# Indirect scatters and gathers of an expert layer, each piece waiting for the landing of the one in front

## The diff under test

A ring SW with a single place is added, which all scatters and gathers of all batches take; a piece gives it back when both of its transfers have landed. The planner thus starts a piece only after the planned landing of the one in front, and the program waits for that landing on GpSimd's queue ahead of each piece. Four costs in the planner's table change as well: rstd 1500 to 2000 ns, scatter and gather 2500 to 2230 ns with 1500 in place of 2000 ns to landing, down 670 to 750 ns. Buffers, transfers and arithmetic are the same.

```diff
-    TK, FC = Ring("TK", 2), Ring("FC", 1)
+    TK, FC, SW = Ring("TK", 2), Ring("FC", 1), Ring("SW", 1)
...
-            s = add("rstd", [("pool", 1500, "rstd")], dict(v=[s["stats"]]), b=b, of="mv")
+            s = add("rstd", [("pool", 2000, "rstd")], dict(v=[s["stats"]]), b=b, of="mv")
...
-            s = add("rstd", [("pool", 1500, "rstd")], dict(v=[s["squares"]]), b=b, of="ss")
+            s = add("rstd", [("pool", 2000, "rstd")], dict(v=[s["squares"]]), b=b, of="ss")
...
-            placed = [add("scatter", [("pool", 2500, "")], dict(slots=slots, y=r2, zero=zeroed), b=b, i=i, xn=xn,
-                          dmas=lambda s: [("y_out%s" % b, 2, 2000)])["dma"] for i in range(NT)]
+            placed = []
+            for i in range(NT):
+                s = add("scatter", [("pool", 2230, "")], dict(slots=slots, y=r2, zero=zeroed), dict(sw=SW), b=b, i=i, xn=xn,
+                        dmas=lambda s: [("y_out%s" % b, 2, 1500)])
+                s.use["sw"].give(s["dma"])
+                placed.append(s["dma"])
...
-                down = add("down", [("pe", 670, "down_mm")], dict(src=[s["gated"]], before=[down["down_mm"]] if t % GROUP else []),
+                down = add("down", [("pe", 750, "down_mm")], dict(src=[s["gated"]], before=[down["down_mm"]] if t % GROUP else []),
...
-                    s = add("gather", [("pool", 2500, "")], dict(rows=rows_out, slots=slots), dict(pt=PT) if pt is None else {}, b=b, c=c, i=i, pt=pt,
-                            dmas=lambda s, c=c: [("g_in%s_%s" % (b, c), 2, 2000)])
+                    s = add("gather", [("pool", 2230, "")], dict(rows=rows_out, slots=slots), dict(pt=PT, sw=SW) if pt is None else dict(sw=SW), b=b, c=c, i=i, pt=pt,
+                            dmas=lambda s, c=c: [("g_in%s_%s" % (b, c), 2, 1500)])
+                    s.use["sw"].give(s["dma"])
...
             # in scatter(s), ahead of its two transfers
+                w.wait_all(s.use["sw"].after)
...
             # in gather(s), ahead of its two transfers
+                w.wait_all(s.use["sw"].after)
```

## The computation

```python
x = L0_attn_a_x                       # (4, 1024, 128)
...
x = x + _L1_attn_a_ref(_layernorm(x), ...)
x = x + _L1_ffn_ref(_layernorm(x), ...)      # experts
x = x + _L1_attn_b_ref(_layernorm(x), ...)
x = x + _L1_ffn_ref(_layernorm(x), ...)      # experts

def _L1_ffn_ref(x, gate_w, rms_w, W1, W2, W3):
    E, K = (8, 2)
    DM, DE = (128, 352)
    ...
    y = _rmsnorm(x, rms_w)
    logits = jnp.einsum('bsd,ed->bse', y, gate_w)
    vals, idx = jax.lax.top_k(logits, K)
    w = jax.nn.softmax(vals, axis=-1)
    ...
    h = jax.nn.silu(up) * gate
    out = jnp.einsum('bsen,emn->bsem', h, W3)
    comb = jnp.einsum('bsem,bse->bsm', out, w_full)
    return x + comb
```

## Where the time went without the edit

| | |
|---|---|
| time, median of 3 runs | 2764.83 us (2760.24 to 2775.6) |
| the profiled execution | 2763.12 us, span 2761.3 us |
| TensorE (PE) busy | 2295.1 us, 83% |
| VectorE (DVE) busy | 1627.0 us, 59% |
| ScalarE (ACT) busy | 1433.9 us, 52% |
| GpSimd (POOL) busy | 629.3 us, 23% |
| scatters, L1616 | 128 transfers, 124.6 us busy, 973 ns each |
| gathers, L1625 | 128 transfers, 124.2 us busy, 971 ns each |
| mean granted TensorE clock | 0.937 |

### Its profile

The page is one execution under the profiler, slowest core; times in us unless marked ns, Lnnn a source line. Parts: engine busy times, 40 slices in busy tenths (PEclk is TensorE's granted clock), DMA queues, the critical chain, the costliest instruction groups (busy, mean ns, idle before and its releaser), DMA issues. The chain is left out here.

```text
span 2761.3 us, 49304 instructions
## 1 busy us (share of the span) xinstructions
PE 2295.1 (83%) x19922; PEld 1235.8 (45%) x19922; DVE 1627.0 (59%) x3487; ACT 1433.9 (52%) x2129; POOL 629.3 (23%) x549
## 2 busy tenths in 40 slices
PE   3477788787788999999999998986888977988883
PEld 2011122132123243335544544585577855676783
DVE  5899988988774043124532655465457566565553
ACT  1166666656667978887576554431331334434220
POOL 4110000011011031112420324234124444035422
PEclk7599999999999999999999998998899998999997
DMA  5620000001001020222221133256357643356884
GB/s 138 189 70 25 14 25 13 21 18 43 13 13 41 10 55 24 64 55 67 70 71 29 47 93 103 80 188 198 97 159 225 214 122 112 99 175 202 260 257 122
DMA packets 167373, 264.05 MB, mean 96 GB/s; under 512 B 21592, under 2 KB 91744, under 8 KB 167144
## 3 DMA queue, kind: packets, MB, share of 16 engines
q1 hardware_dynamic: 154792, 242.00, 29.6%
q0 software_dynamic: 8192, 16.79, 2.0%
q10 hardware_dynamic: 4160, 2.10, 0.3%
HBM read 186.42 MB, written 74.95 MB: 95 GB/s over the span
## 5 line engine op out<-in xcount | busy, mean ns | idle before, releaser
L1215 ACT ACTIVATE PT<-PS 128x1024 f32<-128x1024 f32 (+3 forms) x1216 | 1036.7, 908 | 516.2 <-PE PS L1050 511.6
L1419 DVE TENSOR_REDUCE MS<-PS 128x2 f32<-128x1024 f32 (+3 forms) x736 | 775.6, 1098 | 167.0 <-PE PS L1031 161.8
L1067 PE MATMUL PS<-PT,VA 128*9 128x512 f32 (+8 forms) x6720 | 564.3, 440 | 16.2 <-ACT PT L1215 12.9
L1050 PE MATMUL PS<-QO,KO 51*128 51x512 bf16 (+10 forms) x3360 | 451.2, 307 | 90.4 <-DVE MS L1419 47.9
L1031 PE MATMUL PS<-KO,QO 48*128 48x512 bf16 (+3 forms) x1984 | 296.6, 325 | 96.0 <-DVE MS L1419 42.4
L1050 PEld LDWEIGHTS PS<-QO,KO 51*128 51x128 bf16 (+4 forms) x3360 | 153.1, 94 | 434.2 <-ACT PT L1215 154.2
L1116 PE MATMUL PS<-SG,WB 128*128 128x128 f32 x2208 | 296.5, 289 | 39.3 <-DMA WB<-in_mW 34.7
L1237 ACT ACTIVATE HM<-PS 128x384 f32<-128x384 f32 x184 | 90.2, 491 | 428.0 <-PE PS L1116 428.0
L1116 PEld LDWEIGHTS PS<-SG,WB 128*128 128x128 f32 x2208 | 278.0, 203 | 50.0 <-DMA WB<-in_mW 39.3
L1031 PEld LDWEIGHTS PS<-KO,QO 48*128 48x128 bf16 (+1 forms) x1984 | 110.4, 97 | 356.9 <-DVE MS L1419 163.6
L1448 DVE RECIPROCAL RC<-PS 128x16 f32<-128x16 f32 x144 | 36.5, 253 | 347.5 <-PE PS L1077 347.2
(11 more groups left out here) (175 smaller groups left out, 2493.6 us busy)
## 6 DMA issues: line engine op xcount, KB each, us to landing
WB<-in_mW SPq DMA_DIRECT2D x184, 576.0 KB, 4.9
scr_o<-OB SPq DMA_DIRECT2D x40, 256.0 KB, 3.6
PT<-scr_y SPq DMA_DIRECT2D x16, 512.0 KB, 5.2
KO<-scr_k_full SPq DMA_DIRECT2D x32, 204.0 KB
scr_k_full<-PQ SPq DMA_DIRECT2D x24, 256.0 KB
scr_q_full<-PQ SPq DMA_DIRECT2D x24, 256.0 KB
QO<-scr_q_full SPq DMA_DIRECT2D x32, 192.0 KB
scr_q_causal<-PQ SPq DMA_DIRECT2D x24, 256.0 KB
```

Source lines behind the costliest of these rows:

```text
L1050: p = mm(pb[0:kn, h2, at:at + tn], k[:, k0:k0 + kn], q[:, t0:t0 + tn], start=not masked, stop=True, skip_group_check=masked)
L1067: p = mm(bank[32 * h:32 * h + D + 1, c0:c0 + tn], va[0:kn, :], pt[0:kn, h % 2, at:at + tn], start=s["first"] and j == 0, stop=s["last"] an ...
L1215: e = activation(pt[0:r, :, a:b], ps[0:r, :, a:b], ACT.Exp, scale=s["A"].scale)
L1419: v.tensor_reduce(to, got, AX.X, ALU.max).then_inc(S["top"], 1)
```

## Measured

New time over old: 1.0558, so slower.

| | before | after |
|---|---|---|
| time, median | 2765.39 us (8 runs) | 2921.48 us (8 runs, 2913.95 to 2930.91) |
| ratio | | 1.0558, interval 1.0535 to 1.0582 |
| span of the profiled execution | 2761.3 us | 2922.0 us |
| granted TensorE clock, mean | 0.937 | 0.916 |

What follows compares the result with a forecast made beforehand. With experts running TensorE was taken as the busy engine, with only the last batch's gathers surely on the path setting the end. The sum was 2764.8 + 11 (tail) + 4 (other rounds) = 2780 us, range 2750 to 2812.

Steps and rivals of the forecast that it cites:

- the price of a piece in a quiet queue: On GpSimd, two transfers that wait for the landing in front take 4.1 us in place of 2.5.
- the tail: The last batch's gathers, at the kernel's end: eight pieces take 32.5 us in place of 21.3, adding 11 us.
- while other batches have matmuls left this is mostly hidden: Scatters and gathers before the last batch's gathers: 11 to 21 us longer each, mostly covered by TensorE's work, 4 us allowed.
- the new order of the plan: All five engines: the changed costs make the planner reorder them, with no clear sign; no us added, only a wider range.
- the rival that was named: Planner fills gaps between GpSimd's pieces; TensorE regains 32 us, less the tail's 11: 2744 us; faster by over 0.5%: chance 0.17.
- The growth of a round: The eight rounds of scatters and the other gathers on GpSimd grow by 11 to 21 us each.

## Review

### Why the prediction was wrong

Forecast were 2780 us, measured 2921.48.

**Right: the price of a piece in a quiet queue, and the tail.** The forecast said that a piece of two transfers takes 4.1 us in place of 2.5 once it waits for the landing in front, and the last round 32.5 us in place of 21.3. The trace of the kernel after has 3.99 and 32.35 us. It took nearly the shortest landing for that and was right to: the landings at the end took 2.48 to 2.59 us. For one transfer issued from GpSimd the Trainium skill ("DMA: Bandwidth & Descriptors", section "Anatomy of one DMA — SWDGE (gpsimd) path") gives about 2.0 us plus bytes over 436 GB/s; by that, an estimate of 2.15 us for these 64 KB. The shortest landings here, 2.2 us for a scatter and 2.4 for a gather, are close to it; the medians in the changed kernel, 3.0 and 3.4, are longer.

**Wrong, and the main cause: "while other batches have matmuls left this is mostly hidden", for which 4 us were allowed.** It was said of all rounds (a round is the 16 scatters or the 16 gathers that GpSimd issues for one batch) but the last batch's gathers. With the order of every engine kept as in the changed kernel and only the waits left out, it took 2812.61 us; with them 2921.48. The waits themselves cost 109 us, of which the forecast tail explains 11. In the order of the kernel before, waits alone cost 231 us (3000.67 against 2769.56), every second one of them 103, those of the scatters alone 101: the loss goes roughly by the number of waits, and the rounds of both kinds count. The forecast read the busy shares (TensorE 82.8 of 100 us, GpSimd 52.5) as the sign that a longer round on GpSimd would be covered. They say that TensorE has work, not that it may start it. The order of every engine is fixed when the program is built, and a landing that comes later holds the instruction that waits for it and all that stand behind it. The chain of waits, followed back from the end to the first scatter, shows what the waits did: in the changed kernel 184 us of it are landings of gathers and 127 us landings of scatters, in the same order without the waits 18 us and none. Behind 69 of the 80 landings the chain goes on with GpSimd's own next transfer, so whole rounds lie on it; GpSimd, busy 22% of the time, sets the pace there. At one place 40 us of one batch's scatters and then 45 us of another's gathers follow one another (2682 to 2768 us).

From the end of a round the delay passes to the other engines. Behind one round of gathers the last landing (6.47 us) is followed by the batch's combine on VectorE, by HM, the gated activations of another batch's expert tile, which stands behind it in VectorE's order, and by TensorE's matmuls on that HM, within 3.3 us of the landing. VectorE's idle time ahead of the combines rose from 35.4 us (same order, no waits) to 122.1 us (with them), 87 us more beside the 109 us of time; TensorE's wait for HM rose from 52.9 to 115.4 us. The scatters' rounds must pass theirs on by other ways too: with their waits alone, in the old order, the kernel lost 101 us while the combines' wait rose by 19 us only (42.2 to 61.4). TensorE's wait for expert weights rose by 41 us in it (34.7 to 75.6) and VectorE's for the buffer that the scatters read by 23 us (8.6 to 31.6). That the waits cost the 109 us is shown by leaving them out. By which of these ways how much of it passes is read from the traces; no kernel was run with the combines moved elsewhere. The Trainium skill ("TensorE: Matmul & The Clock Gate", section "Architectural detail: the array is 16× 32×32, not 1× 128×128") says that ScalarE and VectorE work off their queues strictly first in, first out; the trace agrees where the chain was read: the HM of another batch's tile starts less than 0.1 us after the combine's end.

The kernel before had the sign already, in the same chain from which the tail was taken:

```profile
2676.83 5.21 DMA PT<-scr_o,SL
2682.05 0.03 issue
2682.07 2.19 DVE X L1534 x8
2684.26 0.48 DVE HM L1518
2684.74 0.02 issue
2684.76 0.57 DVE HM L1520
2685.33 0.04 issue
2685.37 1.50 PE PS L1125 x6
```

A gather of a batch that isn't the last one stands on the chain 84 us ahead of the end, with another batch's expert tile behind it. The forecast took only the last batch's gathers as "surely" on the path.

**Wrong too: the new order of the plan "with no clear sign", counted as nothing.** The planner's costs alone, four numbers and no new wait, made the kernel 72 us slower (2842.05); adding to that plan the ring, the rule that one piece is planned behind the landing of another, still without waits in the program, gave back 29 (2812.61). So the order accounts for 43 us (2812.61 against 2769.56 beside it). Some of it arises ahead of any scatter: TensorE was busy 97.5 of the 100 us from 1500 on before, and 81.4 in the new order without waits, and the first scatter starts 18 us later. Which of the four numbers does it wasn't tried.

**In sum** 2769.56 + 72.49 (costs) - 29.44 (the ring in the plan) + 108.87 (the waits) = 2921.48 us. Each term is the difference of two kernels, so the sum has to come out; it tells the sizes in this sequence alone. The terms aren't independent: the ring with its waits but the old costs took 2838.03 us, so dropping the four cost edits would have saved 83 us of the change. And the rival that was named, truer costs and finer gaps on GpSimd that let the plan fill TensorE's gaps (2744 us), is refuted by the 2842.05 us of the costs alone and the 2812.61 us of costs and ring without waits. The new order does soften the waits: 109 us in place of 231.

**The growth of a round** was forecast nearly right, and still no help: 11 to 21 us each were expected. In the changed kernel the seven rounds ahead of the last took 34 to 46 us, 14 to 25 more than in the kernel before. It is the share of this growth that is exposed that was missed. In the old order with the waits alone, seven successive rounds grew by 121 us and the round behind them started 105 us later.

### What to carry to other kernels

Where every engine's order is fixed ahead of time, a longer latency is hidden only if the instructions queued behind its consumer can wait; look in the chain of waits for that consumer and for what stands behind it on its engine, well before the end too, rather than at busy shares. Count all the rounds that lie one behind the other: here 59 to 71% of GpSimd's idle time at the added waits came out as time in the unchanged order (103 of 174 us with every second wait, 101 of 164 with the scatters' waits, 231 of 327 with all). And a static plan has to be planned again with the wait in it, while any change of its costs must be timed by itself: four "truer" costs were worth 72 us the wrong way.

### What the runs showed of the hardware

- An indirect transfer of 64 KB keeps GpSimd for 0.94 to 0.96 us (medians), with 0.30 us to the next, while its landing takes from 2.2 us to 8.3 us after its start: with the waits alone in the old order (3000.67 us) the medians are 2.3 us for the scatters and 2.5 for the gathers. In the new order they are 4.6 and 4.4 us without the waits, 3.0 and 3.4 with them. So transfers issued back to back land later each, but the issues of a round of them are done in 20 us where nothing comes between, and in 31 to 46 in pairs that wait for each other.
- The mean granted TensorE clock fell with the waits, 0.937 before, 0.933 in the new order without waits, 0.916 after, 0.900 with the waits alone, as TensorE's busy share fell, 83, 82, 79 and 78%. So more matmuls ran at the lower of the clock's two levels: the down matmuls took 307 ns each after, against 291 before and 294 in the new order without waits. TensorE's busy time grew by 24 us; how much of it lies in the 156 us was not measured.
